# Second layer's expert tiles: float32 products as three float16 products, weights read at register addresses

**Trace summary.** How to read it: one execution, slowest core, us unless ns; L and a number is a source line. 1 busy time by engine, 2 the same in 40 slices (tenths; PEclk the granted TensorE clock), 3 DMA queues, 4 the chain that set the end, 5 groups by cost and what they waited for, 6 DMA issues and landing times.

```text
span 2769.7 us, 77615 instructions
## 1 busy us (share of the span) xinstructions
PE 2541.8 (92%) x29398; PEld 1961.8 (71%) x29398; DVE 1632.1 (59%) x7990; ACT 1047.3 (38%) x3280; POOL 414.6 (15%) x481
## 2 busy tenths in 40 slices
PE   7999999999999998988999998999996999999887
PEld 5777777777777777777999996555882333378476
DVE  5666666666666666665555554665443566662565
ACT  2223333333332222225666664112552333343555
POOL 1001000000000000001111111332440000000444
PEclk9999999999999999999999998999998999989999
DMA  9925454222112100006777776221443431000024
GB/s 311 331 90 209 163 178 164 71 71 68 57 62 98 41 11 10 8 11 226 254 252 255 255 251 215 94 79 60 140 131 128 169 114 63 0 0 0 27 77 143
DMA packets 175046, 338.61 MB, mean 122 GB/s; under 512 B 33528, under 2 KB 104800, under 8 KB 163104
## 3 DMA queue, kind: packets, MB, share of 16 engines
q1 hardware_dynamic: 155488, 283.98, 30.9%
q0 software_dynamic: 17344, 48.78, 4.9%
q10 hardware_dynamic: 1920, 1.84, 0.2%
HBM read 188.60 MB, written 145.95 MB: 121 GB/s over the span
## 4 chain that ended last, share of the span: by engine, by line
PE 75%; DVE 14%; ACT 4%; issue 4%; DMA 1%; POOL 0%; SPq 0%; DVEq 0%; POOLq 0%; ACTq 0%
PE bank L1859 18%; PE bank L2028 7%; PE bank L2039 7%; PE bank L1846 6%; PE bank L2134 4%; DVE rhpart L1287 3%; PE bank L2235 3%; PE bank L2279 3%; PE bank L2351 3%; PE bank L2185 2%; PE bank L2196 2%; ACT bank L822 2%; PE bank L2143 2%; PE bank L2328 2%; PE bank L2440 2%
## 5 line engine op out<-in xcount | busy, mean ns | idle before, releaser
L1859 PE MATMUL bank<-h_high,WB 128*128 128x8 f16 x9216 | 415.8, 169 | 33.6 <-DVE h_high L1302 26.3
L1859 PEld LDWEIGHTS bank<-h_high,WB 128*128 128x128 f16 x9216 | 341.6, 105 | 120.9 <-DVE h_high L1302 68.7
L1859 PE MATMUL bank<-rhpart,WB 128*128 128x8 f16 x6144 | 285.6, 171 | 86.3 <-DVE rhpart L1287 33.6
L1859 PEld LDWEIGHTS bank<-rhpart,WB 128*128 128x128 f16 x6144 | 241.6, 106 | 130.3 <-DVE rhpart L1287 129.4
L1859 PE MATMUL bank<-h_low,WB 128*128 128x8 f16 x4608 | 296.8, 170 | 0.0
L1846 PE MATMUL bank<-XT,WB 128*128 128x128 f32 x768 | 295.3, 482 | 0.0
L2028 PE MATMUL bank<-WA,WB 128*128 128x256 f16 x1872 | 256.3, 274 | 3.2 <-DMA b_up<-b_cols 3.2
L2039 PE MATMUL bank<-WB,hid 128*128 128x256 f16 x1872 | 254.9, 273 | 0.0
L822 ACT ACTIVATE bank<-bank 128x16 f32<-128x16 f32 x512 | 86.0, 168 | 416.5 <-PE bank L1859 416.5
L1398 DVE SCALAR_TENSOR_TENSOR hid<-WA,hid 128x256 f16<-128x256 f32 x312 | 132.0, 423 | 187.9 <-ACT hid L882 187.9
L1302 DVE TENSOR_TENSOR_SCAN h_high<-mix_times,bank 128x32 f16<-128x32 f32 x512 | 113.1, 221 | 199.0 <-ACT bank L828 199.0
(11 more groups left out here) (373 smaller groups left out, 4390.7 us busy)
## 6 DMA issues: line engine op xcount, KB each, us to landing
WB<-w_parts SPq DMA_DIRECT2D x80, 1024.0 KB, 5.2
tile_rows<-WA SPq DMA_DIRECT2D x32, 2176.0 KB, 12.7
WA<-tile_rows SPq DMA_DIRECT2D x78, 272.0 KB, 4.3
w_parts<-WB SPq DMA_DIRECT2D x36, 512.0 KB, 3.2
WB<-in_L_ffn_w SPq DMA_DIRECT2D x32, 512.0 KB, 4.9
GB<-gates SPq DMA_DIRECT2D x8, 2048.0 KB
WA<-expert_rows SPq DMA_DIRECT2D x16, 512.0 KB
WB<-expert_rows SPq DMA_DIRECT2D x16, 512.0 KB
```

The costliest lines, as they stand in the source:

```text
L1859: last = nc.tensor.matmul(bank[:, m * width + s * B:m * width + (s + 1) * B], wpart[:, g, w, k, m * P:(m + 1) * P], part[a][:, k * B:(k + ...
```

**Starting point.**

| | us |
|---|---|
| median of 3 runs | 2772.7 (2771.85 to 2773.51) |
| the profiled execution | 2771.66 |
| its span, first to last instruction | 2769.7 |
| mean granted TensorE clock | 0.979 of full |

**Computes.**

```
def _L1_cond_ref(x, t_emb, router_W, router_bias, w1, w3, w2, W1e, W2e):
    D, HS, HE, E, K = (256, 512, 256, 8, 2)
    shared = jax.nn.silu(xf @ w1) * (xf @ w3) @ w2
    s = jax.nn.sigmoid((jnp.concatenate([xf, tf], axis=-1) @ router_W).astype(jnp.float32))
    _, topk_idx = jax.lax.top_k(s + router_bias, K)
    ...
    h = jax.nn.gelu(jnp.einsum('nc,ech->enh', xf, W1e), approximate=False)
    y = jnp.einsum('enh,ehc->enc', h, W2e)
    routed = jnp.einsum('ne,enc->nc', combine, y)
    return ((shared + routed) / (N_SHARED + K)).reshape(Bb, Tt, C)
```

**Change tried.** The second layer's expert products are made like the first layer's: as three float16 products of halves. The halves of `W1e` and `W2e` are made during the GRU as 8 more units (44 in place of 36) and stored in `we_parts`; they are loaded to SBUF where the float32 weights lay, with the same bytes, and stay there. TensorE itself reads the expert of the tile from `etab` into a register (`expert_of`) and its matmuls address that expert's halves by it; ScalarE's copies are gone. `narrow_up` and `narrow_down` take the place of `small_tile`, and the downs come one tile behind. ScalarE makes the high half of the transposed rows (`narrow_high`) and of the hidden values, VectorE the low halves. The results alternate between banks 4 and 5, so VectorE weights a tile in one instruction. The ring for the places and gates of rows has 8 entries instead of 4.

```diff
+        we_parts = nc.dram_tensor("we_parts", [2, P, E, 2, 2 * D], F16, kind="Internal").ap()
...
-        y_dest = sb("y_dest", [P, 4, ES], U32)
-        y_gate = sb("y_gate", [P, 4, ES])
+        YRING = 8
+        y_dest = sb("y_dest", [P, YRING, ES], U32)
+        y_gate = sb("y_gate", [P, YRING, ES])
...
-        w1e = WB[:, 0:4096].rearrange("p (e k f) -> p e k f", e=E, k=KD)
-        w2e = WB[:, 4096:8192].rearrange("p (e f d) -> p e f d", e=E, f=FE)
-        w1_up = [WA[:, 4096 + i * 512:4608 + i * 512].rearrange("p (k f) -> p k f", k=KD) for i in range(2)]
-        w1_down = [WA[:, 5120 + i * 512:5632 + i * 512].rearrange("p (f d) -> p f d", f=FE) for i in range(2)]
+        we_pair = [WB[:, i * 4096:(i + 1) * 4096].bitcast(F16).rearrange("p (e n c) -> p e n c", e=E, n=2) for i in range(2)]
+        w1e_pair = we_pair[0].rearrange("p e n (k f) -> p e n k f", k=KD)
+        w2e_pair = we_pair[1].rearrange("p e n (f d) -> p e n f d", f=FE)
...
-        FIRST_W3 = E * 4 + 0
-        UNITS = E * 4 + 4
+        FIRST_W3 = E * 4 + 8
+        UNITS = E * 4 + 12
...
+                if u < FIRST_W1E + E:
+                    one = bass.ds((u - FIRST_W1E) % 4 * 2, 2)
+                    if u < FIRST_W1E + 4:
+                        return t["L1_cond_W1e"].rearrange("e (k p) f -> p e k f", p=P)[:, one]
+                    return t["L1_cond_W2e"].rearrange("e (f p) d -> p e f d", p=P)[:, one]
...
-            sp.dma_start(w1e, t["L1_cond_W1e"].rearrange("e (k p) f -> p e k f", p=P)).then_inc(w1_loaded, 16)
-            sp.dma_start(w2e, t["L1_cond_W2e"].rearrange("e (f p) d -> p e f d", p=P)).then_inc(w1_loaded, 16)
+            for i in range(2):
+                sp.dma_start(we_pair[i], we_parts[i]).then_inc(w1_loaded, 16)
...
-            def expert_of(n):
-                return bass.ds(act.value_load(etab[0:1, 0, bass.ds(n, 1)], min_val=0, max_val=E - 1), 1)
-            def copy_up(i, expert):
-                nc.scalar.copy(w1_up[i], w1e[:, expert]).then_inc(up_copied, 1)
-            def copy_down(i, expert):
-                nc.scalar.copy(w1_down[i], w2e[:, expert]).then_inc(down_copied, 1)
-            def small_tile(i, n, last):
+            def narrow_high(n, x):
+                act.wait_ge(xgT_psum, NET + n + 1)
+                act.wait_ge(S["up_psum"], UP0 - FE + n * FE)
+                nc.scalar.mul(xgT_pair[:, x % 2, 0].rearrange("p k c -> p (k c)"), banks[6][:], XSCALE).then_inc(xgT_high, 1)
+            def narrow_hidden(n, x):
                 for f in range(FE):
-                    c = n * FE + f
+                    c, slot = n * FE + f, (x * FE + f) % RING
                     act.wait_ge(S["up_psum"], UP0 + c + 1)
+                    act.wait_ge(S["hid_ready"], UP0 + c + 1)
+                    nc.scalar.activation(hid_full[:, slot], banks[slot][:, 0:ET], ACT.Gelu, scale=1.0 / ASCALE).then_inc(S["act_hid"], 1)
+                    act.wait_ge(S["act_hid"], NET * F0 + RING + c + 1)
                     act.wait_ge(S["hid_used"], USED0 - RING + c + 1)
-                    nc.scalar.activation(hid[:, i * FE + f, 0:ET], banks[i * FE + f][:, 0:ET], ACT.Gelu).then_inc(S["hid_ready"], 1)
-                if last > 1:
-                    copy_up(i, expert_of(n + 2))
-                if last > 0:
-                    following = expert_of(n + 1)
-                    act.wait_ge(S["hid_used"], USED0 + n * FE)
-                    copy_down(1 - i, following)
-            act.wait_ge(etab_ready, 2)
+                    nc.scalar.mul(hid_pair[:, slot, 0], hid_full[:, slot], XSCALE).then_inc(hid_high, 1)
             act.wait_ge(ffn[1]["out_done"], NTILE)
             S = ffn[0]
-            act.wait_ge(w1_loaded, 5 * 16)
-            copy_up(0, expert_of(0))
-            copy_up(1, expert_of(1))
-            copy_down(0, expert_of(0))
+            narrow_high(0, 0)
             with act.Fori(0, NET // 4) as n4:
                 for x in range(4):
-                    small_tile(x % 2, n4 * 4 + x, 2)
+                    narrow_high(n4 * 4 + x + 1, x + 1)
+                    narrow_hidden(n4 * 4 + x, x)
             for n in range(NET // 4 * 4, NET):
-                small_tile(n % 2, n, NET - 1 - n)
+                if n + 1 < NET:
+                    narrow_high(n + 1, n + 1)
+                narrow_hidden(n, n)
...
-                V.tensor_copy(y_gate[:, x], xrow[:, x % 2, :, 1])
+                if l == 0:
+                    V.tensor_copy(y_gate[:, x], xrow[:, x % 2, :, 1])
+                else:
+                    V.tensor_scalar(y_gate[:, x], xrow[:, x % 2, :, 1], 1.0 / ASCALE, None, ALU.mult)
                 if l == 0:
                     high, low = (xgT_pair[:, x % 2, i].rearrange("p k c -> p (k c)") for i in range(2))
                     V.tensor_scalar(high, banks[6][:], HSCALE, None, ALU.mult).then_inc(xgT_high, 1)
                     dve.wait_ge(xgT_high, n + 1)
                     V.scalar_tensor_tensor(low, banks[6][:], HSCALE, high, ALU.mult, ALU.subtract).then_inc(xgT_ready, 1)
                 else:
-                    V.tensor_copy(flat(xgT[:, x % 2]), banks[6][:]).then_inc(xgT_ready, 1)
+                    high, low = (xgT_pair[:, x % 2, i].rearrange("p k c -> p (k c)") for i in range(2))
+                    dve.wait_ge(xgT_high, NET + n + 1)
+                    V.scalar_tensor_tensor(low, banks[6][:], XSCALE, high, ALU.mult, ALU.subtract).then_inc(xgT_ready, 1)
...
-                    for m in range(ES):
-                        ins = V.tensor_scalar(yrow[:, i, m], banks[4 + m][:, 0:D], y_gate[:, x, m:m + 1], None, ALU.mult)
+                    ins = V.tensor_tensor(yrow[:, i], banks[4 + i][:].rearrange("p (s d) -> p s d", s=ES),
+                                          y_gate[:, x].rearrange("p (s a) -> p s a", a=1).to_broadcast([P, ES, D]), ALU.mult)
...
+            def narrow_low(n, x):
+                for f in range(FE):
+                    slot = (x * FE + f) % RING
+                    dve.wait_ge(hid_high, NET * F0 + n * FE + f + 1)
+                    V.scalar_tensor_tensor(hid_pair[:, slot, 1], hid_full[:, slot], XSCALE, hid_pair[:, slot, 0], ALU.mult, ALU.subtract
+                                           ).then_inc(ffn[0]["hid_ready"], 1)
             def narrow_tiles():
                 take_rows(1, 0, 0)
-                with dve.Fori(0, NET // 4) as n4:
-                    for x in range(4):
-                        take_rows(1, n4 * 4 + x + 1, (x + 1) % 4)
-                        tile_out(1, n4 * 4 + x, n4 * 2 + x // 2, x, False)
-                for n in range(NET // 4 * 4, NET):
+                for n in range(YRING):
+                    if n >= 2:
+                        tile_out(1, n - 2, (n - 2) // 2, n - 2, False)
+                    take_rows(1, n + 1, (n + 1) % YRING)
+                    narrow_low(n, n)
+                with dve.Fori(1, NET // YRING) as n8:
+                    for x in range(YRING):
+                        tile_out(1, n8 * YRING + x - 2, n8 * (YRING // 2) + x // 2 - 1, (x - 2) % YRING, False)
+                        take_rows(1, n8 * YRING + x + 1, (x + 1) % YRING)
+                        narrow_low(n8 * YRING + x, x)
+                for n in range(NET // YRING * YRING, NET):
+                    tile_out(1, n - 2, (n - 2) // 2, (n - 2) % YRING, False)
                     if n + 1 < NET:
-                        take_rows(1, n + 1, (n + 1) % 4)
-                    tile_out(1, n, n // 2, n % 4, False)
+                        take_rows(1, n + 1, (n + 1) % YRING)
+                    narrow_low(n, n)
+                for n in (NET - 2, NET - 1):
+                    tile_out(1, n, n // 2, n % YRING, False)
...
-            def small_tile(i, n, last_tile, n2):
-                U = ffn[0]
-                pe.wait_ge(up_copied, n + 1)
+            U = ffn[0]
+            def expert_of(n):
+                return bass.ds(pe.value_load(etab[0:1, 0, bass.ds(n, 1)], min_val=0, max_val=E - 1), 1)
+            def narrow_up(n, x, e):
+                for f in range(FE):
+                    slot = (x * FE + f) % RING
+                    pe.wait_ge(U["act_hid"], NET * F0 + n * FE + f + 1)
+                    for k in range(KD):
+                        for w, part in PARTS:
+                            last = nc.tensor.matmul(banks[slot][:, 0:ET], w1e_pair[:, e, w, k, f * P:(f + 1) * P].rearrange("p a m -> p (a m)"),
+                                                    xgT_pair[:, x % 2, part, k], start=k + w + part == 0, stop=(k, part) == (KD - 1, 1))
+                    last.then_inc(U["up_psum"], 1)
+            def narrow_down(n, x, e):
+                pe.wait_ge(U["out_free"], NET + n)
+                for h in range(FE):
+                    slot = (x * FE + h) % RING
+                    pe.wait_ge(hid_high, NET * F0 + n * FE + h + 1)
+                    for w, part in PARTS:
+                        if part:
+                            pe.wait_ge(U["hid_ready"], READY0 + n * FE + h + 1)
```

(46 more changed lines are left out.)

26 lines of the change are left out of this document (15 added, 11 removed).

**Estimate beforehand.** TensorE's own work was taken to bound the second layer's expert stage: 38 x (3.89 - 3.15) = 28.1 us saved, +0.6 at the start, together -27.5, giving 2745 us on the median; range 2739.5 to 2762.5, chance 0.82.

**After the run.** Run time went down by 0.51%.

| | before | after |
|---|---|---|
| median of 5 runs each, same chip | 2771.85 (2770.02 to 2773.51) | 2757.91 (2756.38 to 2759.12) |
| ratio after/before | | 0.9949, 95% interval 0.9938 to 0.9961 |
| profiled execution | 2771.66 | 2758.91 |
| its span | 2769.7 | 2757.2 |
| mean granted clock | 0.979 | 0.979 |

The kernel became faster by 13.9 us, 0.5%. The forecast was 27.5 us. The direction and the source of the gain (less TensorE work per tile) came as forecast, half of the gain did not come.

The account below looks back on a forecast made before the run.

Parts of the forecast that it names:

- TensorE's own work: Second layer's expert tiles: 24 float16 matmuls and 4 transposes at 109 ns, 3.06 us a tile instead of 3.89.
- Rival (a): Second layer's expert tiles: nothing opens, queue deep enough and rows in time, 3.06 us a tile, 2741.8 us; chance 0.20.
- Address operations: TensorE's sequencer: 12 address writes a tile, hidden beside the matmuls, exposed cost 0 to 12 x 0.04 us.
- The table read: TensorE's sequencer: one read a tile behind the transposes, nearly covered by 0.6 us of queued work; exposed 0 to 0.65 us.
- T: Time of one second-layer expert tile, from when rows are there and the sequencer may go; taken as 3.15 us.
- Row loads: SyncE's loads of tile n+2: a loop of 5.9 us against 6.1 for two tiles, fits but late next.
- Rival (b): Row loads set the pace in the second layer's expert tiles: 3.38 to 3.6 us a tile, 2754 to 2762; chance 0.17.
- (c): Second layer's expert tiles: the table read is never covered, 3.71 us a tile, 2766 us; chance 0.07.
- (d): TensorE's sequencer does not run ahead of matmuls at register addresses: 4.19 us a tile, slower, 2784 us; chance 0.07.
- ScalarE, VectorE, GpSimd: Their work per tile, 2.2 to 2.4, 2.4 and 2.2 us, runs beside TensorE's 3.06 us.
- Start and end of the stage: Second layer's expert stage: +0.6 us at the start for rows' halves made one after the other, 0 at the end.
- The splitting: Eight more units of weights split in GRU turns 22 to 25, hidden by idle time: 0, between -0.2 and +0.2 us.

Follow-up runs that it names:

- const_loop: The changed kernel with expert 3 fixed for all narrow tiles, so no table reads or register addresses, loop and branch kept: 2743.2 us, ratio 0.9898.
- rows_early: The written-out loop (unroll) with SyncE's row load released by VectorE's second reading of the row instead of by the low half: 2744.1 us, ratio 0.9896.
- both: The written-out loop (unroll) with the table read ahead of the transposes' wait and the row load released early: 2745.3 us, ratio 0.9896.
- read_no_address: The written-out loop (unroll) with one table read a tile kept, but expert 3 at a constant address, so no address operations: 2748.0 us, ratio 0.9908.
- unroll: The changed kernel with TensorE's loop over four narrow tiles written out for all 39, one table read a tile, no branch: 2750.1 us, ratio 0.9926.
- both_loop: The changed kernel's own loop of four tiles with the read ahead of the wait and the row load released early: 2758.4 us, ratio 0.9943.
- split_only: The kernel before with only the eight added units of weights split in the GRU's turns, nothing reading them: 2770.9 us, ratio 0.9999.

**Why the prediction was right or wrong.**

**TensorE's own work, right.** 109 ns for each of 28 instructions, 3.06 us a tile: const_loop, rows_early and both run at 3.08, and single tiles at 3.05 to 3.06. Rival (a) of the prediction, 2742, is what the change would have given without the sequencer's losses.

**Address operations, right.** Priced at 0 to 12 x 0.04 and taken as hidden. Each takes 46 ns, and rows_early hides all twelve.

**The table read, wrong, and this is the step that failed.** The prediction said that 0.6 us of queued work covers nearly all of the read and that "the lead is rebuilt within the tile". Three things were wrong in it. First, it counted one read a tile; the loop of four has five, and the fifth stands beside the branch. Both are in the order of the new program and I did not price them. A turn takes 2.1 us more than its products (14.3 against 4 x 3.06), and writing the loop out gives 7.4 of the 15.2 us that lie between the changed kernel and rows_early, each against the kernel before beside it. Second, the lead is not a property of the queue. Ahead of the transposes stands a wait, and the sequencer does not pass it before the rows have landed and the last low half is made. Its lead there is the slack of the row load, 0.2 to 1.1 us in the tiles looked at (read_no_address, unroll) and none where the rows come late, however fast it was before. The prediction had the formula for this, T from the time at which the sequencer may go, but the 0.6 us of lead it asked for were taken from the first layer's stage. Third, the time for a row load shrank with the tiles: two tiles are 1.7 us shorter at 3.06 than at 3.89. In the prediction's own term, T was to be 3.15 us and was 3.51.

The Trainium skill (Advanced Engine Details and Errata, Engine Queue Depths) gives TensorE a queue of 64 instructions. The runs neither show nor refute it. The longest lead read here is 2.0 us (in both a read begins at 1992.6, and the transposes that follow it at 1994.59), which is 18 instructions of 109 ns with their weight loads, and a wait cuts it in every tile before a deeper queue could show. Here the wait set the lead, and not a queue's depth.

**Row loads, half right.** Rival (b) gave 2754 to 2762, and 2757.9 lies in it, but not for its reason; that the time fell inside the stated range is to that extent luck. In the changed kernel TensorE waits for a row load twice, 1.1 us in all, and letting the rows come earlier in the loop changes nothing (both_loop). Only when the loop's end is gone do they set 0.2 us a tile, and not through their length, which stays near 3.0 us from issue (one in unroll took 5, from 1971.31 to 1976.4), but through the 1 us that they are issued too late. The late low half as their release was there to be read in the prediction's own chain (0.76 + 0.62 + 0.68 + 0.2), which took that wait for given.

**Rivals (c) and (d), excluded.** Reads are covered where there is lead (rows_early), and with matmuls at register addresses the sequencer is 0.96 us ahead there (read at 1966.8, transposes at 1967.76).

**ScalarE, VectorE, GpSimd, right.** The durations agree within 0.03 us and none of them is waited for at length; const_loop shows that all three keep 3.06 us a tile.

**Start and end of the stage, mis-sized.** Forecast +0.6 and 0. The stage's first transposes came 2.9 us later than before. The twelve traces of changed kernels are 0.6 to 3.8 us late there, the added units are not the reason (split_only), and the delay stands already in the GRU; its cause stays open. From the last transposes to the pair load lie 13.05 us, before 10.66 (2072.37 to 2083.03): +2.4. Of these 1.4 are TensorE's: "one tile behind" leaves 60 products behind the last transposes, 6.5 us, instead of 24 float32 records of 216 ns, 5.2. Some 0.8 are the last weighting, which begins 0.04 us after the last down before and 0.83 after it now, since it waits for the store of an earlier row. The prediction had put the end at nothing.

**The splitting, right.** Nothing on the whole, by split_only; the four turns took 0.8 us more, where 0.2 was the bound, and the turns behind them gave it back.

The sum by its own steps: 38 x 0.42 = 15.9 us from the tiles (3.93 on average before, the first included, 3.51 after), -2.9 at the start, -2.4 at the end, 10.6 at the pair load; the span shows 12.5, and the 1.9 in between lie in the later stages, which the change does not touch and which no run tested.

**What to carry to other kernels.**

As these runs show it, a wait on a sequencer sets its lead back to the slack of what it waits for. Register work, table reads above all (0.47 us each, per value and not per instruction), belongs ahead of such a wait or needs slack made for it; the first thing to look for is a release signal that comes later than the last real use, as here, where 1 us of it was worth 0.2 us in each tile. When a loop's tile becomes shorter, price what stands at the loop's head: what is hidden behind a long tile need not be behind a short one.
